# Bias and mask of two 77-key cross attentions added by VectorE instead of by identity matmuls; ScalarE takes both transpose banks

**Trace summary.** How to read it: one execution, slowest core, us unless ns; L and a number is a source line. 1 busy time by engine, 2 the same in 40 slices (tenths; PEclk the granted TensorE clock), 3 DMA queues, 4 the chain that set the end, 5 groups by cost and what they waited for, 6 DMA issues and landing times. The chain is left out here.

```text
span 601.6 us, 11871 instructions; the slowest of 8 cores (593.0 to 601.6 us)
## 1 busy us (share of the span) xinstructions
PE 567.9 (94%) x4498; PEld 464.2 (77%) x4498; DVE 383.5 (64%) x827; ACT 353.5 (59%) x760; POOL 66.7 (11%) x75
## 2 busy tenths in 40 slices
PE   6999899979999999799899999999898999999897
PEld 6777799965644444586689999997788999997675
DVE  4667556566899996107355777845555777745557
ACT  3465666641477777634456777743468888853460
POOL 0485453310000000000000000000000000000011
PEclk9999999996999999999888898999998988999987
DMA  7994000017910000029524856442006646100000
GB/s 194 285 237 128 19 1 2 2 31 260 275 42 1 3 2 1 1 77 308 146 46 150 272 198 217 147 141 89 1 1 209 211 155 226 42 2 2 1 1 17
DMA packets 44230, 62.31 MB, mean 104 GB/s; under 512 B 7727, under 2 KB 37260, under 8 KB 43982
## 3 DMA queue, kind: packets, MB, share of 16 engines
q1 hardware_dynamic: 44174, 61.56, 32.9%
HBM read 57.83 MB, written 5.03 MB: 104 GB/s over the span
## 5 line engine op out<-in xcount | busy, mean ns | idle before, releaser
L2164 DVE TENSOR_REDUCE self_mp<-ps 128x1 f32<-128x512 f32 x128 | 81.3, 684 | 10.0 <-PE ps L2032 7.5
L1636 DVE TENSOR_TENSOR f_hl<-ps,f_hh 128x256 fp32r<-128x256 f32 x112 | 47.4, 423 | 57.4 <-ACT ps L1588 51.4
L2136 ACT ACTIVATE self_pr<-ps 128x1024 f32<-128x1024 f32 x64 | 65.4, 1025 | 26.1 <-PE ps L2097 26.1
L1478 PE MATMUL ps<-f_xh,f_w1h 128*128 128x256 f32 x224 | 66.9, 299 | 0.0
L1478 PE MATMUL ps<-f_w2h,f_hh 128*128 128x256 f32 x224 | 65.8, 294 | 0.0
L1479 PE MATMUL ps<-f_xl,f_w1h 128*128 128x256 f32 x224 | 65.5, 293 | 0.0
L1480 PE MATMUL ps<-f_w2h,f_hl 128*128 128x256 f32 x224 | 65.5, 293 | 0.0
L1479 PE MATMUL ps<-f_w2l,f_hh 128*128 128x256 f32 x224 | 65.5, 292 | 0.0
L1480 PE MATMUL ps<-f_xh,f_w1l 128*128 128x256 f32 x224 | 65.5, 292 | 0.0
L1478 PEld LDWEIGHTS ps<-f_xh,f_w1h 128*128 128x128 f32 x224 | 45.8, 205 | 0.5 <-issue 0.3
L1479 PEld LDWEIGHTS ps<-f_xl,f_w1h 128*128 128x128 f32 x224 | 45.8, 204 | 0.2
(11 more groups left out here) (381 smaller groups left out, 1289.7 us busy)
## 6 DMA issues: line engine op xcount, KB each, us to landing
raw<-in_f_w SPq DMA_DIRECT2D x38, 1024.0 KB, 9.3
raw<-in_fa_w SPq DMA_DIRECT2D x2, 1024.0 KB, 13.5
self_kk<-self_keys SPq DMA_DIRECT2D x1, 2048.0 KB, 14.6
bias_table<-bias_by_offset SPq DMA_DIRECT2D x2, 616.0 KB, 10.3
x_tok<-in_x_rows SPq DMA_DIRECT2D x4, 256.0 KB, 5.6
square_a_sb<-in_square_a SPq DMA_DIRECT2D x1, 1024.0 KB, 8.2
rows_a<-in_rows_a SPq DMA_DIRECT2D x1, 1024.0 KB, 11.2
square_slots<-in_square_s SPq DMA_DIRECT2D x1, 1024.0 KB, 13.9
```

The source lines that it names most:

```text
L1478: pe.matmul(out, st_h, mv_h, start=first, stop=False, skip_group_check=True)
L1636: dve.tensor_tensor(hl[:, f % RING, :], full, hh[:, f % RING, :].bitcast(F32), ALU.subtract).then_inc(h_split, 1)
L2136: act.activation(pr[:, step // 2 % 2, :, heads[0]:heads[0] + 2, :].rearrange("p k h q -> p h k q"), m.ps[:, 2 * (step % 2):2 * (step % 2) ...
L2164: dve.tensor_reduce(mp[:, g % 2, i, j, half:half + 1], source, AX, ALU.max).then_inc(misc_free, 1)
```

**Timings so far.**

| what | us |
|---|---|
| time, median of 2 runs (600.92 to 601.51) | 601.21 |
| the profiled execution: its own time | 603.76 |
| its span (core 3, the slowest; the others 593.0 to 599.1) | 601.6 |
| PE / DVE / ACT busy over the span | 567.9 / 383.5 / 353.5 |
| xb, first score matmul to end of last product into `t` (276.45 to 295.46) | 19.0 |
| xc, the same (410.77 to 430.71) | 19.9 |
| xd, the same (548.35 to 568.92) | 20.6 |

**Task.**

```python
def _L1_xattn_ref(q, k, v, mask, wq, bq, wk, bk, wv, bv, wo, bo):      # xb
    scores = jnp.einsum('bhqd,bhkd->bhqk', qh, kh) / jnp.sqrt(jnp.float32(D_K))
    scores = jnp.where(mask == 0, jnp.float32(-1000000000.0), scores)
    attn = jax.nn.softmax(scores, axis=-1)
    ctx = jnp.einsum('bhqk,bhkd->bhqd', attn, vh)
...
def _L2_xattn_ref(query_states, key_value_states, wq, wk, wv, wo, rel_bias):   # xc
    bias = compute_bias(rel_bias, T, S)          # (1, heads, T, S), by relative position
    scores = jnp.einsum('bhtd,bhsd->bhts', q, k) + bias
    weights = jax.nn.softmax(scores, axis=-1)
    attn = jnp.einsum('bhts,bhsd->bhtd', weights, v)
...
def _L3_xattn_ref(x, context, context_mask, Wq, bq, Wk, bk, Wv, bv, Wp, bp):   # xd
    att = jnp.einsum('bhtd,bhsd->bhts', q, k) * (1.0 / jnp.sqrt(jnp.float32(D)))
    att = jnp.where(mask == 0, -jnp.inf, att)
    att = jax.nn.softmax(att, axis=-1)
    att = jnp.nan_to_num(att, nan=0.0)
    y = jnp.einsum('bhts,bhsd->bhtd', att, v)
...
    x = x + _L2_xattn_ref(_layernorm(x, axis=-1), ctx_1024, ...)
    x = x + _L2_ffn_ref(_layernorm(x, axis=-1), ...)
    x = x + _L3_xattn_ref(_layernorm(x, axis=-1), ctx_1024, mask_BxS2_ik0, ...)
    x = x + _L3_ffn_ref(_layernorm(x, axis=-1), ...)
```

**Modification.** For xc and xd the identity matmul on the scores is dropped. VectorE instead adds the bias table (xc) or the mask row `low`, now [128, 77] and broadcast over heads (xd), from PSUM into `sc`, and takes maximum and subtraction from `sc`. ScalarE evacuates both transpose banks in one instruction in xc and xd; xa keeps the split. In xb, xc and xd the scores of unit n+2 wait for that first VectorE instruction of unit n, no longer for its subtraction.

```diff
--- before.py
+++ after.py
@@ -242,7 +242,7 @@
     fpu = KD // nr
     share = hv // (4 * fpu)
     LAG = 2
-    low_heads = 8 if adjust == "replace" else 4
+    low_heads = 4 if by_chunks else 8
     value_banks = 1 if by_chunks else 2
     names = ["kv_full", "kv_evac", "val_set", "diag", "q_full", "q_evac", "s_full", "s_max", "s_sub", "exp",
              "t_full", "t_evac_low", "t_evac_high", "o_full", "log", "recip", "o_evac"]
@@ -250,8 +250,8 @@
      t_full, t_evac_low, t_evac_high, o_full, log, recip, o_evac) = r.semaphores(name, names)
     if adjust in ("keep", "replace"):
         adj, = r.semaphores(name, ["adj"])
-    if adjust == "replace":
-        replaced, = r.semaphores(name, ["replaced"])
+    if adjust:
+        adjusted, = r.semaphores(name, ["adjusted"])
 
     def sb(nm, shape, dt=F32):
         return r.buffer(f"{name}_{nm}", shape, dt)
@@ -277,7 +277,7 @@
     if adjust == "keep":
         mask_i, mask_c = small["mask_b"], small["mask_bT"]
         keep = sb("keep", [P, S2])
-        low = sb("low", [P, 4, S2])
+        low = sb("low", [P, S2])
         keep_c = sb("keep_c", [S2, 1])
     if adjust == "bias":
         bias_t = biases.table
@@ -319,18 +319,12 @@
             if by_chunks and n % (CW // P * nr) == 0:
                 pe.wait_ge(q_evac, KD * (n // (CW // P * nr) + 1))
             if n >= 2:
-                pe.wait_ge(s_sub, n - 1)
+                pe.wait_ge(adjusted if adjust else s_sub, n - 1)
             for j in range(nj):
                 fb, h = (hv * part + 4 * j) // hb, (hv * part + 4 * j) % hb
                 to = m.ps[:, 2 * (n % 2) + j, 0:4 * S2]
-                added = adjust in ("keep", "bias")
                 mm = pe.matmul(to, qT[:, fb, i * P:(i + 1) * P], k_diag[:, fb, h:h + 4, :].rearrange("p h s -> p (h s)"),
-                               start=True, stop=not added)
-                if adjust == "keep":
-                    mm = pe.matmul(to, m.ident[:, :], low[:, :, :].rearrange("p h s -> p (h s)"), start=False, stop=True)
-                if adjust == "bias":
-                    head = hv * part + 4 * j
-                    mm = pe.matmul(to, m.ident[:, :], bias_t[:, i, head:head + 4, :].rearrange("p h s -> p (h s)"), start=False, stop=True)
+                               start=True, stop=True)
             mm.then_inc(s_full, 1)
 
         def turn(n):
@@ -363,8 +357,6 @@
         pe.wait_ge(diag, KD)
         pe.wait_ge(kv_evac, KD + share)
         pe.wait_ge(val_set, 2 + share)
-        if adjust == "keep":
-            pe.wait_ge(adj, 3)
         for n in range(NU + LAG + 1):
             if n < NU:
                 scores_of(n)
@@ -485,7 +477,8 @@
             dve.tensor_scalar(keep_c[:, :], mask_c[:, :], 0.0, None, ALU.not_equal).then_inc(adj, 1)
             dve.tensor_scalar(keep[:, :], mask_i[:, :], 0.0, None, ALU.not_equal).then_inc(adj, 1)
             dve.wait_ge(adj, 2)
-            dve.tensor_scalar(low[:, :, :], keep[:, :].unsqueeze(1).broadcast_to([P, 4, S2]), -1.0, BIG, ALU.add, ALU.mult).then_inc(adj, 1)
+            dve.tensor_scalar(low[:, :], keep[:, :], -1.0, BIG, ALU.add, ALU.mult).then_inc(adj, 1)
+            dve.wait_ge(adj, 3)
         if adjust == "replace":
 
             dve.tensor_scalar(cap[:, :, :], mask_i[:, :, :], 0.0, None, ALU.not_equal).then_inc(adj, 1)
@@ -512,8 +505,14 @@
                 dve.wait_ge(exp_done, n - 1)
             source = m.ps[:, 2 * (n % 2):2 * (n % 2) + nj, 0:4 * S2].rearrange("p j (h s) -> p j h s", s=S2)
             if adjust == "replace":
-                dve.tensor_tensor(s4, source, cap[:, i:i + 1, :].unsqueeze(1).broadcast_to([P, nj, 4, S2]), ALU.min).then_inc(replaced, 1)
-                dve.wait_ge(replaced, n + 1)
+                dve.tensor_tensor(s4, source, cap[:, i:i + 1, :].unsqueeze(1).broadcast_to([P, nj, 4, S2]), ALU.min).then_inc(adjusted, 1)
+            if adjust == "keep":
+                dve.tensor_tensor(s4, source, low[:, :].unsqueeze(1).unsqueeze(1).broadcast_to([P, nj, 4, S2]), ALU.add).then_inc(adjusted, 1)
+            if adjust == "bias":
+                head = hv * (n % nr)
+                dve.tensor_tensor(s4, source, by_bank(bias_t[:, i, head:head + hv, :]), ALU.add).then_inc(adjusted, 1)
+            if adjust:
+                dve.wait_ge(adjusted, n + 1)
                 source = s4
             dve.tensor_reduce(mx4, source, AX, ALU.max).then_inc(s_max, 1)
             dve.wait_ge(s_max, n + 1)
```

**Outcome.** New time over old: 0.9951, so close to no change.

The changed kernel took 599.00 us (median of 43 runs) against 600.96 us (42 runs of the kernel before); the ratio of the two is 0.9951, 95% interval 0.9933 to 0.9970, which is 2.9 us less (1.8 to 4.0). The profiled execution took 598.11 us, its slowest core (core 1) 596.3 us and the others 587.9 to 592.1 us.

The account below looks back on a forecast made before the run. TensorE's identity matmuls were taken to bound the middle of xc and xd, with VectorE the bound afterwards. 601.2 - 3.2 = 598.0 us, plus 1.2 us for a clock fall, gave 599.2 us, 8 in 10 between 595.6 and 602.6.

Parts of the forecast that it names:

- The second attention is a model of what the other two become: xc and xd become like xb, VectorE-bound: start gains 1.0 us, middle nothing, tail 0.5 us, about 1.6 us each.
- The output-bias pass: In xb's tail: a pass of about 0.65 us that xc lacks, taken off xb's 8.1 us when compared with xc's 7.9.
- The earlier refill is worth nothing: Score banks: refilling them earlier gains nothing, since in xb VectorE already runs without a gap between units.
- The third attention loses its full clock, a little under an even chance, and 1.2 us are booked for it: After xc, without identity matmuls, the clock falls as after xb on the core ending last: near 2.8 us, booked at 1.2.
- the slow side: xc loses full clock and keeps a reduced one into the experts, xd's fall becomes longer: 603 us; no separate chance given.
- the clock term: The 1.2 us booked for a clock fall after xc, raising the forecast from 598.0 to 599.2 us.

**Why the prediction came out right, and where one step missed.**

**Main cause.** The kernel is 2.9 us faster (ratio 0.9951, 0.9933 to 0.9970) because the third and the fourth attention are 1.55 us shorter each, 19.9 to 18.4 and 20.6 to 19.0 us on every core, 3.1 us together. Of each 1.55 us, 1.04 come at the start, since the first softmax instruction no longer waits for the identity matmuls on the scores, and 0.47 in the tail, between the last subtraction and the last product: the third unit's transposes start 0.57 us before the last subtraction ends, where they started 0.74 us after it, and so the last unit's start 0.44 us sooner behind it (2.31 us, before 2.75). It takes both halves of the change. With ScalarE's evacuation alone, identity matmuls kept, the two attentions took 19.8 and 20.5 us: 0.1 us less each. With VectorE's addition alone, transpose banks still split, they took 19.5 and 20.1 us where the clock held (0.5 us less each), but 20.1 to 26.7 us on 11 (third attention) and 12 (fourth) of 16 cores where it fell; on average over eight cores of one execution the two together took 3.3 us more than in the kernel before, and the whole stood at 1.0116 of the kernel before (0.9986 to 1.0246, not clear of noise). With both, 18.4 and 19.0 us.

**"The second attention is a model of what the other two become": right.** The prediction cut an attention into a start (first score matmul to first softmax instruction), a middle (to the end of the last subtraction) and a tail (to the last product), and took each from the second attention. This one already had VectorE's three operations per unit and ScalarE's evacuation. The terms taken from it came true to within 0.05 us: 1.0 us at the start (first softmax instruction 2.38 us after the first score matmul, then 1.34), nothing in the middle (9.62, then 9.58 us), 0.5 us in the tail (7.94, then 7.47 us). The output-bias pass that it took off the second attention's tail, about 0.65 us, measured 0.62 when it was left out (8.09, then 7.47 us). In the middle one limit replaced another. Before, the four units' softmax began 2.07, 2.97 and 2.95 us apart (413.15, 415.22, 418.19 and 421.14 on core 3, third attention), paced by TensorE's score and identity matmuls, and the last unit needed two operations of VectorE, 1.6 us more. After, they begin 2.37 us apart, paced by VectorE, and the last unit needs three operations, 2.4 us. Both come to 9.6 us. The Trainium skill, "VectorE: DVE Perf Modes", section on the TRN2 errata, gives (N + 151) / 0.96 ns for a float32 tensor_tensor addition of N elements; worked out at 616 elements, that is an estimate of 799 ns. The trace agrees: 799 to 800 ns for the subtraction from SBUF, and 793 ns for the new addition, which reads PSUM.

**"The earlier refill is worth nothing": right.** The change lets the scores of a unit start once VectorE's first instruction has read their banks. With the wait for its last one, the subtraction, put back the three attentions took 19.0, 18.4 and 19.0 us, as without it. Then the scores wait 0.8 us in all for VectorE, and VectorE still waits for none of them after the first.

**The evacuation: right by the model, but its weight was not seen.** The prediction treated the move as a part of the new shape and gave it no price. In the two attentions it decides the sign. With the addition moved and the banks still split, VectorE's copy stands behind the softmax of the next units in VectorE's program; with VectorE as the bound it comes late, the next transposes wait for the bank, and TensorE idles 2.55 us in one piece where it idles 1.23 us in the changed kernel. Around the end of that idle time the clock fell in 23 of 32 cases (16 cores, two attentions). Before the change TensorE had score and identity matmuls to do until the copy was there (third attention on core 3: copy ended at 420.42, the next transposes began at 420.94 with no gap before them). The Trainium skill, "PSUM — Partial Sum Buffer", section "Engine vs sequencer instructions", says that VectorE's queue is strictly first in, first out. By that rule a copy cannot pass a softmax instruction, and the trace agrees: in the run with the banks split the transposes of unit 0 had ended at 413.60, but the copy started at 416.36, right behind the subtraction of unit 2 (415.64, 0.80 us).

**"The third attention loses its full clock, a little under an even chance, and 1.2 us are booked for it": wrong.** It lost it on none of eight cores, with TensorE less busy than before (4.69 of 6 us in its last stretch, before 5.50). The prediction had read the full clock there as the work of the identity matmuls, and the falls after the second attention as the lack of them. Its own rows spoke against that: in the 6 us after the third attention TensorE was busy for 4.50 us at full clock, and the last identity matmul had ended 9.6 us before the attention did. And the fourth attention had those matmuls too and fell on 14 of 16 cores. The third differs from both in that its projection adds no output bias. With the bias left out of the second and the fourth as well, the falls to 0.50 at their ends were gone on all eight cores, against 6 of 8 after the second and 4 of 8 after the fourth with it (in both executions of the changed shape, with the early and the late refill, 13 and 7 of 16). So leaving out the one-row matmuls and the waiting around them was enough to hold the clock at that place. They were taken away together, the values in the rest of the program change with them, and which of these it is stays open. The size was off too: a fall of 6.8 us after the fourth attention costs about 2.2 us, where the prediction reckoned 2.8. And the slow side, a reduced clock that lasts into the experts, rested on a misreading: after the second attention core 3 fell once, to 0.50 from 296.3 to 303.2, and the 0.90 read for 302 to 308 is the end of that fall, with 1.00 behind it.

**What stays open.** After the fourth attention the clock fell on 7 of 16 cores with the change and 14 of 16 without it, and a fall of 6.8 us lengthens the rest of the program by about 2.2 us (32.7 against 30.5 us). With the evacuation alone, identity matmuls kept, it fell on 6 of 8 cores, so the difference goes with the addition. It would be worth about 0.9 us, an estimate from these counts (20 of 24 against 7 of 16) and the 2.2 us. But the two shorter attentions (3.1 us) already account for the measured 2.9 (1.8 to 4.0) us, so no gain from the clock is shown in the time of the whole. The prediction's sum without the clock term, 598.0 us, lies nearer to 601.2 x 0.9951 = 598.3 us than the 599.2 us it settled on. That 599.2 is only 0.2 us from the measured median is partly luck: it holds 1.2 us for a fall that did not come.

**What to carry to other kernels.**

Where a sibling stage already has the shape that a change brings, measure its start, middle and tail in the trace and subtract; here that was right to 0.05 us a term. When work moves onto an engine that then becomes the bound, look there for short instructions that another engine waits for, and move them off: here one copy of 0.68 us was served late enough to idle TensorE for 2.55 us. The evacuation alone was worth 0.1 us an attention, the addition alone 0.5 us where the clock held and a loss where it fell, and the two together 1.55 us. Before blaming a clock fall on a lack of work, look for a stage with that same work that falls all the same.

**What the runs showed of the hardware.**

With the addition moved but the transpose banks still split, TensorE's clock went from 2.4 to 1.2 GHz around the end of one idle time of 2.55 us (0.5 us before to 1.8 us after), in the third attention on 11 of 16 cores and in the fourth on 12, and on the core shown it stayed there for 13.7 us (eight transposes 1.99 us instead of 1.07). At the ends of the second and the fourth attention it fell with no idle time over 1.24 us, and leaving out the one-row bias matmuls (0.69 us for each 128 tokens, and the wait around them) was enough to hold it. The same program fell on some cores and not on others at the same place; at the ends of the attentions for 3.4, 6.8 or 10.2 us.
